# Attention and a mixture of experts on eight cores: filler products, a stacked turn of V and another order of the first loads

### Which function is being tuned?

```python
def attention(x, Wq, Wk, Wv, Wo):                    # x: 4 x 1024 x 256
    q = (x @ Wq).reshape(4, 1024, 16, 16).transpose(0, 2, 1, 3)
    k, v = x @ Wk, x @ Wv                            # one head of 16
    s = einsum('bhqd,bkd->bhqk', q, k) * 16 ** -0.5  # causal mask added
    return einsum('bhqk,bkd->bhqd', softmax(s), v) merged @ Wo

x = layernorm(x + attention(x, ...))
y = sum over 32 experts of (silu(x @ wg.T) * (x @ wu.T)) @ wd.T * coefficient
out = layernorm(x + y)
```

### What was edited?

34 filler products (bf16, 256 columns) run on TensorE ahead of the projections, 10 after them, and one after each item of the ring from the 4th to the 26th; their results are not read. The second half of x is loaded after the first; Wqkv and kab are one transfer; ident is loaded by GpSimd's queue. Of the copies into `qs`, those of the high part stay with SyncE and the others move to GpSimd's queue. V goes through a DMA into `vstack` (128 rows) and is turned by one transpose after ring item 9. ScalarE runs an Exp on a spare tile at the start. The maxima rows of chains 1 and 2 are written ahead of other loads, `sel` is loaded after the early weights, the planner has other costs, and the final layer norm goes slot by slot instead of by pairs.

```diff
+V_AT = 9
+BEFORE, BETWEEN, AMONG = 34, 10, 1
+FILLED = 26
...
+def pair_of(x):
+
+    n = S_UNITS[x][0]
+    return x + 1 if (x - S_LAST[n]) % 2 else x
...
-    load, fetch = 3.4, 6.0
+    load, fetch, drain = 3.0, 6.0, 0.1
-    arrive.update({("ring", r): {(0, 1): 3.0, (1, 0): 7.0, (1, 1): 11.0}.get((CHAINS[n][0] // 2, CHAINS[n][1]), 0.0)
+    arrive.update({("ring", r): {(0, 1): 2.0, (1, 0): 5.0, (1, 1): 7.0}.get((CHAINS[n][0] // 2, CHAINS[n][1]), 0.0)
@@ -165,7 +176,7 @@
-        add("ring", ("ring", r), "PE", 0.22 + 0.06 * masks, *needs)
+        add("ring", ("ring", r), "PE", 0.22 + 0.06 * masks + 0.11 * AMONG * (RB <= r < FILLED), *needs)
@@ -173,8 +184,8 @@
-        add("exp", ("exp", x), "ACT", 0.5, ("score", x), *[("values", x - NPR)] * (x >= NPR))
-        add("values", ("values", x), "PE", 0.29, ("exp", x), *([("copy", n - 1)] if n and x == first[n] else []))
+        add("exp", ("exp", x), "ACT", 0.53, ("score", x), *[("values", x - NPR)] * (x >= NPR))
+        add("values", ("values", x), "PE", 0.24, ("exp", pair_of(x)), *([("copy", n - 1)] if n and x == first[n] else []))
@@ -194,7 +205,7 @@
-    now, done, plan = dict.fromkeys(wake, 0.0), {}, []
+    now, done, plan, narrow = dict.fromkeys(wake, 0.0), {}, [], False
@@ -203,11 +214,14 @@
-                    begin = max([now[engine], arrive.get(name, 0.0)] + seen)
+                    free = now[engine] + drain * (engine == "PE" and (kind == "values") != narrow)
+                    begin = max([free, arrive.get(name, 0.0)] + seen)
+        if engine == "PE":
+            narrow = kind == "values"
...
+        def copy_row(engine, i, a, row):
+
+            dst = qs[row * HD:(row + 1) * HD, a * HH:(a + 1) * HH, i * QSPAN:(i + 1) * QSPAN]
+            engine.dma_start(dst, qp[i][a][:, Q_PART[row]]).then_inc((high_rows if row < HIGH else low_rows)[i][a], 16)
+
         with nc.Block() as block:
 
             @block.sync
             def _(sp):
 
-                for i in range(SPANS):
-                    sp.dma_start(xt[:, i], xT[:, i]).then_inc(x_loaded[i], 16)
-
-                parts_done = (q_hi, q_mid, q_lo)
+                sp.dma_start(xt[:, 0], xT[:, 0]).then_inc(x_loaded[0], 16)
+                sp.wait_ge(x_loaded[0], 16)
+                sp.dma_start(xt[:, 1], xT[:, 1]).then_inc(x_loaded[1], 16)
+
                 for i in range(SPANS):
                     for a in range(HA):
-                        for row, part in enumerate(Q_PART):
-                            sp.wait_ge(parts_done[part], i * HA + a + 1)
-                            dst = qs[row * HD:(row + 1) * HD, a * HH:(a + 1) * HH, i * QSPAN:(i + 1) * QSPAN]
-                            sp.dma_start(dst, qp[i][a][:, part]).then_inc(q_loaded[i][a], 16)
+                        sp.wait_ge(q_hi, i * HA + a + 1)
+                        for row in range(HIGH):
+                            copy_row(sp, i, a, row)
+
+                sp.wait_ge(vT_ready, SPANS)
+                sp.dma_start(vstack[:], vT[SROWS:SROWS + HD, :]).then_inc(v_stacked, 16)
 
                 def maxima_rows(n):
...
 
                 def turn_v():
                     pe.wait_ge(ident_loaded, 16)
-                    pe.wait_ge(vT_ready, SPANS)
-                    pe.wait_ge(q_rest, HA)
-                    rows = slice(SROWS, SROWS + HD)
-                    for kb in range(KB):
-                        last = nc.tensor.matmul(v_ps[:, kb * HD:(kb + 1) * HD], vT[rows, kb * P:(kb + 1) * P], ident[rows, rows],
-                                                start=True, stop=True)
-                    last.then_inc(v_done, 1)
+                    pe.wait_ge(v_stacked, 16)
+                    pe.wait_ge(q_rest, SPANS * HA)
+                    nc.tensor.transpose(v_ps, vstack[:], ident[:]).then_inc(v_done, 1)
+
+                def keep_busy(bank, n):
+
+                    even = ones[:].bitcast(BF16)
+                    for _ in range(n):
+                        nc.tensor.matmul(bank[:, 0:2 * P], even[:, 0:P], even, start=True, stop=True)
 
                 def maxima_unit(r):
 
@@ -494,7 +521,10 @@
                         pe.wait_ge(masks_loaded, 32)
 
                     pe.wait_ge(ks_ready, SPANS if r == RB - 1 else span_of(j) + 1)
-                    pe.wait_ge(q_loaded[span_of(j)][a], 16 * len(Q_PART))
+                    if r == RB - 1:
+                        pe.wait_ge(vT_ready, SPANS)
+                    pe.wait_ge(high_rows[span_of(j)][a], 16 * HIGH)
+                    pe.wait_ge(low_rows[span_of(j)][a], 16 * (len(Q_PART) - HIGH))
...
-                    if x == 0:
-                        pe.wait_ge(vs_ready, 1)
                     if x >= RB:
                         pe.wait_ge(exp_done, x - RB + 1)
                     if kb == 0 and i == 0:
@@ -534,6 +562,8 @@
                     n, kb, i = S_UNITS[x]
                     j, a = CHAINS[n]
                     pe.wait_ge(exp_done, x + 1)
+                    if x == 0:
+                        pe.wait_ge(vs_ready, 1)
                     if kb == 0 and i == 0 and n:
                         pe.wait_ge(o_copied, n)
                     late_only = kb == 2 * j + 1
@@ -666,13 +696,21 @@
                     elif k == CHUNKS - 1:
                         last.then_inc(y_done, 1)
 
+                pe.wait_ge(set_up, 1)
+                keep_busy(misc, BEFORE)
                 pe.wait_ge(wqkv_loaded, 16)
                 for i in range(SPANS):
                     project(i)
-                turn_v()
+                keep_busy(ring[0], BETWEEN)
                 for kind, *step in PLAN:
                     if kind == "ring":
                         maxima_unit(*step)
+                        if step[0] == V_AT:
+                            turn_v()
+                        if RB <= step[0] < FILLED:
+                            if step[0] == RB:
+                                pe.wait_ge(q_rest, SPANS * HA)
+                            keep_busy(misc, AMONG)
                     elif kind == "score":
                         scores(*step)
                     elif kind == "values":
@@ -690,9 +728,9 @@
 
             @block.scalar
             def _(act):
-                nc.scalar.dma_start(wqkv[:], Wqkv).then_inc(wqkv_loaded, 16)
-                nc.scalar.dma_start(kab[:], kab_d).then_inc(kab_loaded, 16)
-                nc.scalar.dma_start(ident[:], ident_d).then_inc(ident_loaded, 16)
+                nc.scalar.dma_start(pack[:], pack_d).then_inc(wqkv_loaded, 16)
+                act.wait_ge(set_up, 1)
+                nc.scalar.activation(spare[:], half_pow[:], ACT.Exp).then_inc(warm_act, 1)
...
-                    nc.scalar.copy(vT[SROWS:SROWS + HD, cols], kv_ps[i][SROWS:SROWS + HD]).then_inc(vT_ready, 1)
...
+                for i in range(SPANS):
+                    nc.scalar.copy(vT[SROWS:SROWS + HD, i * KSPAN:(i + 1) * KSPAN], kv_ps[i][SROWS:SROWS + HD]).then_inc(vT_ready, 1)
...
-                dve.wait_ge(v_done, 1)
-                nc.vector.tensor_copy(vs[:, :, 0:HD], v_ps[:, 0:KB * HD].rearrange("p (k d) -> p k d", d=HD)).then_inc(vs_ready, 1)
                 dve.wait_ge(set_up, 1)
-                dve.wait_ge(ident_loaded, 16)
                 for kind, *step in PLAN:
                     if kind == "max":
                         maxima_unit(*step)
+                        if step[0] == V_AT:
+                            dve.wait_ge(v_done, 1)
+                            nc.vector.tensor_copy(vs[:, :, 0:HD], v_ps.rearrange("p (d k) -> p k d", k=KB)).then_inc(vs_ready, 1)
                     elif kind == "finish" and step[2] == "DVE":
                         finish(*step[:2])
                     elif kind == "multiply":
@@ -1035,24 +1074,23 @@
                     elif kind == "route" and step[0] == "logits":
                         route_on(1)
 
-                for pair in range(SLOTS // 2):
-                    both = (2 * pair, 2 * pair + 1)
-                    dve.wait_ge(*((d_done, CHUNKS) if pair else (y_done, 1)))
-                    for n in both:
-                        nc.vector.tensor_tensor(r2[:, n], y_ps[n], x1[:, n], ALU.add).then_inc(r2_ready, 1)
-                    for n in both:
-                        dve.wait_ge(r2_ready, n + 1)
-                        nc.vector.bn_stats(stats2[:, n], r2[:, n]).then_inc(stats2_ready, 1)
-                    for n in both:
-                        dve.wait_ge(stats2_ready, n + 1)
-                        k = link(nc.vector.bn_aggr(mv2[:, n], stats2[:, n]))
-                    then(k)
-                    nc.vector.tensor_scalar(veps2[:, both[0]:both[1] + 1], mv2[:, both[0]:both[1] + 1, 1], EPS, None,
-                                            ALU.add).then_inc(veps2_ready, 1)
-                for n in range(SLOTS):
-                    dve.wait_ge(rstd2_ready, n // 2 + 1)
+                def settle(n):
+                    dve.wait_ge(rstd2_ready, n + 1)
```

(72 more changed lines are left out.)

### Where does the old version spend its time?

One profiled execution on the slowest core, in us unless ns is written; L12 is line 12 of the kernel. 1 busy time (PEld: TensorE's weight loads), 2 busy tenths in 40 slices (PEclk: granted clock), 3 DMA queues, 4 the chain that ended last, 5 costly groups with the idle time before them and its releaser, 6 DMA issues.

```text
span 243.8 us, 5542 instructions; the slowest of 8 cores (238.9 to 243.8 us)
## 1 busy us (share of the span) xinstructions
PE 214.4 (88%) x1632; PEld 149.1 (61%) x1632; DVE 155.2 (64%) x307; ACT 105.2 (43%) x196; POOL 78.9 (32%) x94
## 2 busy tenths in 40 slices
PE   0593978999999999999799979999699999999990
PEld 0452723454543344433789958877578888899980
DVE  0055585889979986200364875898555357798865
ACT  0164113547675856688223424443123423455410
POOL 0401253375557331000000235949024422533302
PEclk9997576999999999999999999999899999999996
DMA  6564897222323000320000040261400002020002
GB/s 93 168 98 104 182 213 192 67 70 67 89 65 115 0 5 0 108 92 0 3 3 3 0 132 0 60 184 32 115 0 0 3 1 62 7 65 0 3 0 87
DMA packets 9971, 15.15 MB, mean 62 GB/s; under 512 B 2349, under 2 KB 7085, under 8 KB 9944
## 3 DMA queue, kind: packets, MB, share of 16 engines
q1 hardware_dynamic: 7960, 9.16, 14.5%
q0 software_dynamic: 1584, 5.20, 9.0%
q10 hardware_dynamic: 400, 0.44, 0.7%
HBM read 13.53 MB, written 0.52 MB: 58 GB/s over the span
## 4 chain that ended last, share of the span: by engine, by line
PE 74%; DVE 8%; issue 7%; DMA 5%; ACT 2%; POOL 1%; DVEq 0%; POOLq 0%; ACTq 0%; SPq 0%
PE ring L619 17%; PE scored L619 16%; PE pv L549 10%; PE ring L500 7%; PE scored L527 7%; DMA wqkv<-in_Wqkv 3%; DMA qs<-mrow 2%; DVE mx L834 2%; PE scored L464 2%; PE scored L476 1%; PE misc L588 1%; PE pv L648 1%; PE ring L504 1%; PE misc L648 1%; PE scored L467 1%
## 5 line engine op out<-in xcount | busy, mean ns | idle before, releaser
L619 PE MATMUL scored<-xr,wg 128*128 128x512 f32 (+1 forms) x270 | 56.0, 359 | 0.8 <-issue 0.6
L834 DVE TENSOR_REDUCE mx<-ring 128x1 f32<-128x512 f32 (+1 forms) x80 | 52.5, 683 | 6.3 <-PE ring L504 3.5
L716 ACT ACTIVATE pr<-scored 128x512 f32<-128x512 f32 x72 | 41.0, 601 | 25.7 <-PE scored L527 11.2
L619 PEld LDWEIGHTS scored<-xr,wg 128*128 128x128 f32 x270 | 44.4, 193 | 7.8 <-issue 1.5
L619 PE MATMUL ring<-wd,hr 128*128 128x256 f32 x288 | 39.7, 295 | 0.2 <-DVE hr L999 0.2
L619 PEld LDWEIGHTS ring<-wd,hr 128*128 128x128 f32 x288 | 37.4, 191 | 0.9 <-issue 0.4
L500 PE MATMUL ring<-ks,qs 104*128 104x512 bf16 (+1 forms) x96 | 33.1, 379 | 1.5 <-DVE mx L834 1.0
L1084 POOL TENSOR_TENSOR wg<-stage,wg 128x768 fp32r<-128x768 f32 x16 | 29.1, 1829 | 16.3 <-ACT wg L770 16.1
L549 PE MATMUL pv<-pr,vs 128*32 128x128 f32 x576 | 29.3, 283 | 1.1 <-ACT pr L716 1.0
L978 DVE SCALAR_TENSOR_TENSOR ga<-th,scored 128x512 f32<-128x512 f32 (+1 forms) x30 | 17.3, 577 | 20.1 <-ACT th L756 19.8
L762 ACT CAST hr<-hf 128x512 fp32r<-128x512 f32 x24 | 14.9, 620 | 33.5 <-DVE hf L992 24.7
(11 more groups left out here) (159 smaller groups left out, 223.5 us busy)
## 6 DMA issues: line engine op xcount, KB each, us to landing
stage<-in_guT POOLq DMA_DIRECT2D x8, 384.0 KB, 4.7
stage<-in_guT SPq DMA_DIRECT2D x8, 384.0 KB, 3.4
stage<-in_dT SPq DMA_DIRECT2D x5, 384.0 KB, 3.2
qs<-qp SPq DMA_DIRECT2D x24, 64.0 KB, 2.6
stage<-in_dT POOLq DMA_DIRECT2D x3, 384.0 KB, 3.5
xt<-in_xT SPq DMA_DIRECT2D x2, 512.0 KB, 8.1
sel<-in_sel POOLq DMA_DIRECT2D x1, 576.0 KB, 12.0
x_own<-in_xo SPq DMA_DIRECT2D x1, 512.0 KB, 5.3
```

The costliest lines, as they stand in the source:

```text
L619: last = nc.tensor.matmul(dst, lhs(a, c), rhs(b, c), start=(first and i == 0), stop=(stop and i == len(pairs) - 1))
L716: nc.scalar.activation(pr[x % NPR][:], scored[x % RB][:], ACT.Exp, scale=SCALE).then_inc(exp_done, 1)
L834: nc.vector.tensor_reduce(dst, bank[:, 0:len(unit) * keys].rearrange("p (n k) -> p n k", k=keys), AX.X, ALU.max).then_inc(ring_free, 1)
```

### What were the times without the change?

| What | Value |
|---|---|
| Time, median of 3 runs | 244.92 us (244.0 to 245.62) |
| The profiled execution: its time, its span | 245.84 us, 243.8 us |
| Busy: PE, PEld, DVE, ACT, POOL | 88%, 61%, 64%, 43%, 32% |
| Spans of the cores | 238.9 to 243.8 us |
| Mean granted clock of the cores | 0.949 to 0.966 |
| xt from in_xT: 2 transfers of 512 KB, median from issue to landing | 8.1 us |
| qs from qp: 24 transfers of 64 KB, median from issue to landing | 2.6 us |
| First products of the projections | 9.04 us |
| First maxima unit on TensorE | 26.21 us |
| First score product (L527) | 38.29 us |

### What did the forecast say?

The prediction saw a chain of latencies before 41 us, then TensorE 99% busy at full clock. Its terms, 2.0 + 2.3 + 3.6 + 2.0 - 1.0 = 8.9 us less, gave 236.0 us, between 230.5 and 240 us.

### What happened to the run time?

The kernel now needs 3.1% less time.

The changed kernel takes 237.37 us (median of 5 runs, 237.19 to 237.98), the kernel before 244.98 us beside it (median of 5). The ratio is 0.9687, with a 95% interval from 0.9667 to 0.9708: 3.1% or 7.6 us faster. In some executions the cores of one die run at a lower clock and all takes longer (251.0 us in one of four of the kernel before with the new order of instructions alone); the ratios leave such executions out.

The account below looks back on a forecast made before the run.

Parts of the forecast that it names:

- an early start is kept: From 41 us on TensorE is busy 99% of the time at full clock, so time gained earlier lasts to the end.
- First loads, 2.0 us less: Loads at the start: the second half of x, 512 KB of 1.4 MB, no longer shares the transfer; about 2.0 us less.
- Projections at the later speed, 2.3 us less: First eight projection products at the later products' speed, 3.75 to 1.7 us, next four a little shorter; about 2.3 us less.
- V's turn off the path, 3.6 us less: Before the maxima: the sixteen tiny products turning V, which hold TensorE until 26.3 us, leave the path; 3.6 us less.
- Copy of the first maxima, 2.0 us less: TensorE's wait for the first copied maxima row: issued ahead of x_own and earlier, 5.2 to about 3 us; 2 us less.
- Fillers, 1.0 us more: 23 fillers among the maxima, some 0.11 us each at full clock, cost 1 us where TensorE has no idle time.
- The tail, a wash: End of the kernel, with the final layer norm slot by slot: no time gained or lost.

### Why the prediction held, and which of its steps failed

The prediction said 236.0 us (230.5 to 240); the kernel takes 237.37 us against 244.98. The sign and the size held, but not the sum behind it: most of the gain came from a part of the change that the prediction didn't price, and of its own terms two had the wrong sign (the first loads cost time, the fillers gave some), one gave almost nothing (the copy) and one put at nothing cost 2.1 us (the tail). That the total came out near is luck.

**The main cause: TensorE's narrow and wide products are kept apart.** The products with V have a stationary tile of 32 columns, the maxima and the scores one of 128. Before, they alternated almost one unit at a time, 65 groups of 72 units; the new planner costs make 26 groups. A unit alone takes 0.36 us and one in a group of six 0.24 us, and a wide product 0.32 us right behind a narrow one against 0.22 us. The kernel before with this order alone took 240.07 us against 245.31 (ratio 0.9769, 0.9719 to 0.9819) and gained 5.5 us between the first score and the experts; the changed kernel without it took 244.0 us (0.9864, 0.9771 to 0.9958) and lost 5.5 us there. All the rest of the change together, the part that the prediction priced and with it the longer tail, was thus worth 1.3 us by the medians and 3.3 us by the ratio, where the prediction had 8.9. The Trainium skill, "TensorEngine Tiling (Array Packing)", Key Properties, says that changing the tiling mode drains TensorE, while another tile of the same mode doesn't; the 0.12 us ahead of a narrow unit and the 0.10 us behind it agree with it, though the runs show the cost of the alternation and not its inside. The prediction read the 99% busy TensorE as a floor that only an earlier start could help, and put the new order at nothing. TensorE was busy in part with the changeovers. Their price by these rows, 0.22 us for each of 38 groups fewer, would be 8.4 us (an estimate); the order alone gave 5.5 us of the stage, and where the rest went isn't shown. That an early start is kept did hold: in the changed kernel, in the one with both halves of x asked for at once and in the one with the final layer norm by pairs the first score starts at 32.0, 30.4 and 32.3 us, and from there to the experts it takes 72.1 to 72.2 us in all three.

**First loads, 2.0 us less: failed.** The step assumed that with fewer bytes under way the first half lands sooner. The first projection product starts at 8.59 us against 8.66, and at 8.70 us in the changed kernel with both halves asked for at once (means of the cores). Nor was x the last to land in the kernel before: on all eight cores the wait of this product ended with the weights (on the slowest 7.7 us from issue, x's first half 7.6 us). Waiting for the first half before asking for the second made the second late. With both asked for at once the maxima start 1.7 us earlier (18.99 against 20.71 us, means of the cores), so the term was a cost of 1.7 us up to there and no gain. How the slowest core's time moves with it stays open, since 237.56 us (ratio 0.9646, 0.9591 to 0.9701) isn't distinct from the changed kernel's.

**Projections at the later speed, 2.3 us less: right in the mechanism, lost again later.** The step took the first eight products at the speed of the later ones. They take 1.97 us in place of 3.75. On the slowest core TensorE then had nothing to do for 3.2 us, waiting for the second half of x, its granted clock fell from 0.98 to 0.50, and the second half's projection took 6.5 us in place of the 3.6 us of the kernel before. The Trainium skill, "TensorE: Matmul & The Clock Gate", Part 1, has the clock throttled by default and released by activity; both the speed behind the fillers and its loss in the pause agree.

**V's turn off the path, 3.6 us less.** The sixteen small products that turned V did leave the path ahead of the maxima. Together the first three terms were to bring the maxima 7.9 us forward, and they came 4.1 us forward; with both halves of x asked for at once they came 5.8 us forward (24.81 to 18.99 us), close to the 5.9 us of the projections and the turn. No run puts V's turn back alone, so its share isn't shown. On the slowest core the third maxima unit was still waiting at 26 us, where before the first began at 26.2 us:

```profile
26.11 0.27 PE L530 MATMUL ring<-ks,qs 104*128 104x256 bf16 x1 [1.90 <-ACT vT L812]
```

What ended last were the copies of V out of the projection's bank (at 25.8 us), but K's last part was ready only 0.2 us before them (24.84 + 0.75 us), so on this core the late second half of x holds this unit more than V does.

**Copy of the first maxima, 2.0 us less: failed.** The step took all 5.2 us of the DMA that copies the first row of maxima for a wait. TensorE stood idle for only 1.2 us of them, and in the changed kernel for none. From the first maxima product to the first score it takes 11.3 us against 11.6, and 11.1 to 11.4 us in the other five kernels. Another reason is argued from the rows and not tested: both plans put 17 items of the ring, 15 units of maxima and two turns, ahead of the first score. There are three banks, so TensorE can write the 17th only when VectorE has done with the 14th, and 12 units of 0.60 to 0.70 us and two turns of 0.27 us make 7.7 to 8.9 us (an estimate). VectorE was busy all of the time from 25 to 30 us in the changed kernel.

**Fillers, 1.0 us more: the wrong sign.** The fillers among the maxima were counted as a cost beside the projections' gain. With no fillers at all the kernel took 239.63 us (0.9753, 0.9702 to 0.9803, against 0.9687, 0.9667 to 0.9708), the maxima started 0.9 us later, and the stretch from the first score to the experts took 73.6 us against 72.1. TensorE's granted clock was 0.69 from 30 to 41 us without them, and 1.00 from 25 to 41 us with them, each on the slowest core. All fillers were left out at once, so what those among the maxima give by themselves isn't shown; against the measured 1.5 us behind the first score no cost of them is seen.

**The tail, a wash: failed.** Taking the final layer norm slot by slot lengthens the tail from 6.7 to 8.8 us. With the pairs put back it took 6.5 to 6.7 us on every core and the kernel 236.05 us (0.9623, 0.9562 to 0.9683).

So the terms came as (means of the cores): 4.1 us up to the maxima (7.9 predicted), 0.3 us for the copy (2.0), 6.7 us from the scores to the experts (a cost of 1.0 predicted), against it 2.1 us in the tail (0) and 0.7 us among the experts (0). That is 8.3 us in the mean of the cores and 7.6 us in the time. The 0.7 us among the experts has no cause shown: with the same expert instructions and the final layer norm by pairs that part took 121.4 us, 1.3 us longer again. The terms that fell short (3.8 and 1.7 us) and the two added costs (2.1 and 0.7 us) make 8.3 us, and the stretch from the scores to the experts came 7.7 us better than predicted: the total is near only because these errors cancel.

### What carries over to other kernels?

A busy TensorE isn't yet a TensorE that can't be faster. Where products of different tile shapes alternate, compare the length of one unit in the chain of waits when it stands alone and when several of its kind stand together; if they differ, a mere reordering is worth up to the difference times the number of changeovers saved (here 5.5 us of 8.4). A diff in a planner's constants changes the order of hundreds of instructions: count what it makes of the order before taking it for tuning.

Holding back a load to get another sooner helps only where the bytes beside it set the landing time, and where the first product waits for that load last: here it waited for the weights last. And where the last operations of a kernel are small and depend on each other, two independent strands taken in turn hide each other's waits, and one at a time they don't.

### What did the runs show that was not expected?

- On the slowest core a 512 KB load at the start takes 7.6 us from issue to landing beside one transfer of 369 KB, and with 1.4 MB in all the products that need it start hardly later (8.66 and 8.70 us against 8.59, means of the cores). The other 512 KB, issued at 8.7 us, took 7.1 us.
- The cores of one execution differ widely in it: the second half's first product starts at 11.7 us on one core and at 16.0 us on another in the changed kernel, at 11.7 to 12.6 us on all when both halves are asked for at once.
- VectorE's sum of 128x256 takes 0.43 us alone and 0.76 us for two in a row without a wait between them, but the next dependent operation starts 0.1 us after the end of the one it needs; a slot by itself takes 1.5 to 1.9 us, and a pair needs 1.9 us.
